# One pool of seven banks in a fused attention kernel: keys and values of a step in one block, mixing in the step of its scores, and an earlier pick of the first expert tile's rows

### Which function is being tuned?

```python
x = x + xattn(layernorm(x), ctx_1024, wq, wk, wv, wo, rel_bias)
x = x + retention_and_mlp(layernorm(x), ...)
x = x + experts(layernorm(x), w_router, b_router, w1, b1, w2, b2)

def xattn(x, ctx, wq, wk, wv, wo, rel_bias):          # B, T, D = 8, 128, 512; S = 2048; H, dh = 16, 32
    q, k, v = shape(x @ wq, T), shape(ctx @ wk, S), shape(ctx @ wv, S)
    scores = einsum('bhtd,bhsd->bhts', q, k) + compute_bias(rel_bias, T, S)
    attn = einsum('bhts,bhsd->bhtd', softmax(scores), v)
    return transpose(attn).reshape(B, T, D) @ wo

def experts(x, w_router, b_router, w1, b1, w2, b2):
    top1 = argmax(softmax(x @ w_router + b_router))
    for e in range(8):
        out += where(top1 == e, gelu(x @ w1[e] + b1[e]) @ w2[e] + b2[e], 0)
```

### Which lines change?

PSUM banks 0 to 6 become one pool in attention: a plan made in Python gives each use the bank whose last use began longest ago, and TensorE waits for that use to be read out (`wait_for`). The order on TensorE in a step becomes transposed scores, keys, values, scores, mixing; the mixing is that of the same step's transposed scores (t-16), but the first group of a batch is mixed together with the second. In the steps with t mod 16 = 2, 3, 4 (`late_values`) the values, and the output projection where there is one (t mod 16 = 3), stay behind the mixing. On VectorE `residual`, which reads the output projection, moves from the end of the step after it to the middle of its own step: behind `shift_scores`, ahead of `maxima`. On ScalarE the copy of the values moves into its own step, and the split of the context behind the copy of the keys. In the router the one-hot matrices of the first five batches are made before the last batch's logits are there, from ranks in bank 4, and TensorE picks batch 0 before the last logits, batch 1 before the counting and the rest after it.

```diff
+def late_values(t):
+    return LAG < t < LAST_T and t % (C * G) in (2, 3, 4)
+
+def bank_plan():
+    place, user = {}, {}
+    last = {at: ("none", 0) for at in range(POOL_BANKS)}
+    stamp = {at: -1 for at in range(POOL_BANKS)}
+    for t in range(STEPS):
+        main = t < LAST_T
+        ring = range(POOL_BANKS if main else RING_BANKS)
+        side = ring if main else (RING_BANKS,)
+        turn = [(("st", HG * (t - LAG) + j), ring) for j in range(HG) if 0 <= t - LAG < LAST_T]
...
+        if main:
+            turn += [(("k", t), ring)] + [(("v", t), ring)] * (not late_values(t))
...
+        i = t - WO_STEP
+        output = [(("out", i // (C * G)), side)] * (i >= 0 and i % (C * G) == 0 and i // (C * G) < B - 1)
+        if not late_values(t):
+            turn += output
+        for a in list(SCORES_EARLY.get(t, ())) + [main_scores(t)] * (FIRST_SCORES <= t <= LAST_T):
+            turn += [(("s", HG * a + j), ring) for j in range(HG)]
+        if late_values(t):
+            turn += [(("v", t), ring)] + output
...
+        for n, (key, banks) in enumerate(turn):
+            at = min(banks, key=lambda x: stamp[x])
             place[key] = at
-            user[key] = last.get(at, ("none", 0))
+            user[key] = last[at]
             last[at] = key
-            count += 1
+            stamp[at] = 64 * t + n
     return place, user
 
+def mixes(t):
+    u = t - LAG
+    if t > LAST_T:
+        return [u - 1] if u - 1 < LAST_T else []
+    if u < 0 or u % (C * G) == 0:
+        return []
+    return [u - 1, u] if u % (C * G) == 1 else [u]
...
 # VectorE, in each step
                     if t in TURN_AT:
                         low_h(TURN_AT[t])
+                    i = t - WO_STEP
+                    if i >= 0 and i % (C * G) == 0 and i // (C * G) < B - 1:
+                        residual(i // (C * G))
                     for a in SCORES_EARLY.get(t, ()):
                         maxima(a)
...
-                    i = t - WO_STEP - 1
-                    if i >= 0 and i % (C * G) == 0 and i // (C * G) < B - 1:
-                        residual(i // (C * G))
...
 # TensorE, in each step
                     if 0 <= t - LAG < LAST_T:
                         scores_turned(t - LAG)
-                    for a in SCORES_EARLY.get(t, ()):
-                        scores(a)
+                    if t in TURN_AT and t < LAST_T:
+                        turn_h(TURN_AT[t])
                     if t < LAST_T:
                         project(t, 0)
+                        if not late_values(t):
+                            project(t, 1)
...
                     if FIRST_SCORES <= t < LAST_T:
                         scores(main_scores(t))
-                    if SUM_FROM <= t - LAG - 1 < LAST_T:
-                        sum_strips(t - LAG - 1)
-                    if 0 <= t - LAG - 1 < LAST_T:
-                        mix(t - LAG - 1)
-                    i = t - TOTAL_STEP
-                    if i >= 0 and i % (C * G) < G and i // (C * G) < B - 1:
-                        sum_up(i // (C * G) * G + i % (C * G))
-                    if t < LAST_T:
+                    for u in mixes(t):
+                        if u >= SUM_FROM:
+                            sum_strips(u)
+                        mix(u)
+                    if late_values(t):
                         project(t, 1)
+                        i = t - WO_STEP
+                        if i >= 0 and i % (C * G) == 0:
+                            output(i // (C * G))
+                    i = of_batches(t, TOTAL_STEP)
+                    if i is not None and i < (B - 1) * G:
+                        sum_up(i)
...
 # router and expert phase
+                def early_spots(b0, b1):
+                    if b0 == 0:
+                        dve.wait_ge(flipped, B)
+                        step(dve.tensor_tensor(r.slot_f[:, 0:EARLY], r.slot_f[:, 0:EARLY],
+                                               bank[4][:, 0:EARLY * E].rearrange("p (b e) -> p b e", e=E)[:, :, 0], ALU.add))
+                    for b in range(b0, b1):
+                        dve.tensor_scalar(r.spot[:, b, :], r.iota, r.slot_f[:, b:b + 1], None, ALU.is_equal
+                                          ).then_inc(env["spot_done"], 1)
...
+def pick(pe, env, b):
+    spot, rows = Route(env).spot, env["z"]
+    pe.wait_ge(env["spot_done"], b + 1)
+    for c in range(DC):
+        mm = pe.matmul(env["bank"][PICK_BANK][:, c * P:(c + 1) * P], rows[:, b, c * P:(c + 1) * P], spot[:, b, :],
+                       start=(b == 0 and c == 0), stop=(b == B - 1 and c == DC - 1))
+    return mm
...
                         flip(B - 1)
+                        pe.wait_ge(down_out, B - 1)
+                        pick(pe, env, 0)
                         logits(B - 1)
...
+                pick(pe, env, 1)
                 ranks()
-                pick_first()
+                for b in range(2, B):
+                    mm = pick(pe, env, b)
+                mm.then_inc(turned, 1)
                 tile(0, 0, 0)
```

More of the change, by code:

```diff
@@ L83, in main_scores, with of_batches @@
     return min(t - 1, 2 * (t - FIRST_SCORES))
-def ring_plan():
-    place, user, last, count = {}, {}, {}, 0
-    for t in range(STEPS):
[L90 to L97, removed]
+def of_batches(t, first):
+    i = t - first
+    return i // (C * G) * G + i % (C * G) if i >= 0 and i % (C * G) < G else None
@@ new lines, in late_values @@
+def late_values(t):
[4 more added lines that the diff above has]
+    stamp = {at: -1 for at in range(POOL_BANKS)}
+    for t in range(STEPS):
+        main = t < LAST_T
+        ring = range(POOL_BANKS if main else RING_BANKS)
+        side = ring if main else (RING_BANKS,)
+        turn = [(("st", HG * (t - LAG) + j), ring) for j in range(HG) if 0 <= t - LAG < LAST_T]
+        if t in TURN_AT and main:
+            turn.append((("h", TURN_AT[t]), ring))
+        if main:
+            turn += [(("k", t), ring)] + [(("v", t), ring)] * (not late_values(t))
+        elif t - LAST_T < TAIL_JOBS:
+            turn.append((("job", t - LAST_T), (RING_BANKS + 1,)))
+        if t == 0:
+            turn.append((("table", 0), ring))
+        if t in TURN_AT and not main:
+            turn.append((("h", TURN_AT[t]), ring))
+        i = of_batches(t, SHIFT_STEP)
+        if i is not None and i < B * G:
+            turn.append((("spread", i), side))
+        if t == STD_STEP + 1:
+            turn += [(("x", b), ring) for b in range(B)]
+        if 0 <= t - Q_STEP < B:
+            turn.append((("q", t - Q_STEP), ring))
+        i = t - WO_STEP
[8 more added lines that the diff above has]
+        if i is not None and i < (B - 1) * G:
+            turn.append((("sum", i), side))
+        for n, (key, banks) in enumerate(turn):
+            at = min(banks, key=lambda x: stamp[x])
@@ L98, in ring_plan @@
             place[key] = at
-            user[key] = last.get(at, ("none", 0))
+            user[key] = last[at]
             last[at] = key
-            count += 1
+            stamp[at] = 64 * t + n
     return place, user
[L105 to L115, removed]
+POOL_BANKS = 7
+PLACE, USER = bank_plan()
+def mixes(t):
[5 more added lines that the diff above has]
+    return [u - 1, u] if u % (C * G) == 1 else [u]
@@ L133, in mixer_phase @@
     bank = env["bank"]
-    ring, misc, kv_bank, o_bank = bank[0:RING_BANKS], bank[5], bank[6], bank[7]
+    misc, o_bank = bank[5], bank[7]
     ident = env["ident"]
@@ L267, in raw_of, with home @@
             return item_raw[i][:, c, :] if i else first_raw[c]
+        def home(*key):
+            return bank[PLACE[key]]
         def h_of(h, b):
@@ L570, in high_h @@
                 def high_h(b):
-                    src = ring[RING_PLACE["h", b]] if b < LAST else misc
+                    src = home("h", b) if b < LAST else misc
                     if b == 0:
@@ L672, in _ @@
                         exponent(t - LAG)
+                    if t in TURN_AT and t < LAST_T:
+                        high_h(TURN_AT[t])
                     if t < LAST_T:
@@ L679, in _ @@
                         item_high(0, 1)
-                    if t in TURN_AT:
+                    if n < B * C - 1:
+                        high_part(n + 1, g)
+                    if t < LAST_T:
+                        keep_v(t)
+                    if t in TURN_AT and t > LAST_T:
                         high_h(TURN_AT[t])
@@ L772, in shift_scores @@
                     for j in range(HG):
[L773 removed]
+                        sc = home("st", HG * u + j)[:].rearrange("p (i t) -> p i t", i=ST)
                         dve.wait_ge(st_mm, HG * u + j + 1)
@@ L788, in maxima @@
                         h = HG * g + j
-                        sc = ring[ring_s(a, j)]
+                        sc = home("s", HG * a + j)
                         dve.wait_ge(s_mm, HG * a + j + 1)
@@ L822, in residual @@
                     dst = x_row[:] if b < LAST else x_res[:, b, :]
```

(160 more changed lines are left out.)

44 lines of the change are left out of this document (14 added, 30 removed).

### What does the profiler show before the change?

How to read it: one execution, slowest core, us unless ns; L and a number is a source line. 1 busy time by engine, 2 the same in 40 slices (tenths; PEclk the granted TensorE clock), 3 DMA queues, 4 the chain that set the end, 5 groups by cost and what they waited for, 6 DMA issues and landing times. The chain is left out here.

```text
span 1909.4 us, 41098 instructions
## 1 busy us (share of the span) xinstructions
PE 1869.7 (98%) x17256; PEld 1434.0 (75%) x17256; DVE 1105.2 (58%) x2101; ACT 818.2 (43%) x1368; POOL 903.5 (47%) x704
## 2 busy tenths in 40 slices
PE   7999999999999999999999999999999999999998
PEld 6777777677677677777677767677777787899997
DVE  4436656556656655755665756756566353555555
ACT  3224344344344344344434434555464241456664
POOL 2116677667667667677677766733450000100004
PEclk9999999999999999999999999999999999899999
DMA  6122122121212212212212211121041202899994
GB/s 218 56 89 78 29 78 62 51 79 50 62 55 69 68 57 64 74 40 70 78 35 78 73 57 51 55 96 46 24 144 39 94 0 92 324 408 361 361 364 147
DMA packets 110266, 204.18 MB, mean 107 GB/s; under 512 B 9824, under 2 KB 47504, under 8 KB 104976
## 3 DMA queue, kind: packets, MB, share of 16 engines
q1 hardware_dynamic: 108816, 197.53, 30.6%
q0 software_dynamic: 1280, 4.20, 0.7%
HBM read 187.52 MB, written 14.18 MB: 106 GB/s over the span
## 5 line engine op out<-in xcount | busy, mean ns | idle before, releaser
L447 POOL TENSOR_TENSOR arena<-arena,probT 128x512 f32<-128x512 f32 x400 | 513.2, 1283 | 235.1 <-ACT probT L538 210.4
L798 DVE TENSOR_REDUCE negm<-bank 128x1 f32<-128x512 f32 x512 | 326.9, 685 | 178.6 <-PE bank L1146 174.2
L779 DVE TENSOR_TENSOR probT<-bank,arena 128x512 f32<-128x512 f32 (+1 forms) x512 | 291.1, 615 | 216.3 <-PE bank L1158 216.3
L538 ACT ACTIVATE probT<-probT 128x1024 f32<-128x1024 f32 x256 | 271.2, 1060 | 241.9 <-DVE probT L779 229.2
L532 ACT ACTIVATE arena<-bank 128x512 f32<-128x512 f32 x128 | 76.4, 597 | 466.4 <-PE bank L1119 466.4
L423 POOL TENSOR_TENSOR h_lo<-ctx_raw,h_hi 128x512 fp32r<-128x512 f32 x124 | 160.6, 1295 | 172.8 <-ACT h_hi L515 168.5
L1176 PEld LDWEIGHTS bank<-probT,arena 128*32 128x32 f32 x4096 | 105.0, 109 | 85.6 <-ACT probT L538 83.7
L1119 PE MATMUL bank<-h_hi,w_hi 128*128 128x512 f32 x512 | 152.8, 420 | 11.3 <-ACT h_hi L515 11.3
L1158 PEld LDWEIGHTS bank<-q,k 32*128 32x128 f32 x4096 | 126.7, 187 | 49.1 <-issue 48.7
L1158 PE MATMUL bank<-q,k 32*128 32x128 f32 x4096 | 151.1, 284 | 2.6 <-DVE negm L798 2.6
L1119 PE MATMUL bank<-w_hi,h_hi 128*128 128x512 f32 x512 | 152.3, 419 | 0.0
(11 more groups left out here) (304 smaller groups left out, 2885.0 us busy)
## 6 DMA issues: line engine op xcount, KB each, us to landing
arena<-w SPq DMA_DIRECT2D x10, 4096.0 KB, 14.6
w_sb<-w SPq DMA_DIRECT2D x40, 1024.0 KB, 7.6
x_res<-bias_table SPq DMA_DIRECT2D x64, 512.0 KB, 5.0
ctx_raw<-ctxT SPq DMA_DIRECT2D x124, 256.0 KB, 3.2
slots<-arena SPq DMA_DIRECT2D x17, 256.0 KB, 3.0
arena<-down SPq DMA_DIRECT2D x11, 256.0 KB, 2.6
b_sb<-b SPq DMA_DIRECT2D x10, 256.0 KB, 7.0
arena<-slots SPq DMA_DIRECT2D x10, 256.0 KB, 6.1
```

The lines of the kernel that those rows point to most:

```text
L447: pool.tensor_tensor(total[:, g], total[:, g], part, ALU.add).then_inc(add_step, 1)
L538: act.activation(pT[:, u % 2, j:j + 2], pT[:, u % 2, j:j + 2], ACT.Exp).then_inc(exp_done, 1)
L779: dve.tensor_tensor(pT[:, u % 2, j, i0:], sc[:, i0:], shift[:, g, j].unsqueeze(1).broadcast_to([P, ST - i0, T]), ALU.add).then_inc(shifted, 1)
L798: dve.tensor_reduce(negm[:, c, h:h + 1], sc[:], AX.X, ALU.max, negate=True).then_inc(max_done, 1)
```

### How long did it take before?

| | |
|---|---|
| time, median of 3 runs | 1907.84 us (1907.4 to 1910.23) |
| the profiled execution | 1911.29 us, span 1909.4 us, granted TensorE clock 0.993 |
| TensorE matmuls busy | 1869.7 us, 98% |
| TensorE busy in 200 to 1000 us of the span | 800.0 of 800 us |
| VectorE, ScalarE, GpSimd busy | 58%, 43%, 47% |
| longest wait of TensorE after its start | 2.8 us |
| `shift_scores`, 128x512 (L779) | 0.615 us each; in steps with bias two of about 0.42 us (L778, L779) |
| `maxima`, 128x512 (L798) | 0.685 us each; in steps with bias 0.425 us for the addition (L795) ahead of it |
| exponent of two heads (L538) | 1.060 us, two in a step |
| `residual` (L823) | 0.68 us |

### What happened to the run time?

The edit cost 2.4% of the run time.

The changed kernel took 1955.03 us (median, 1953.33 to 1955.17), the kernel before 1908.53 us: ratio 1.0237, 95% interval 1.022 to 1.0253. It is slower by 46.5 us, almost twice the 24 us that were forecast, and outside the range. In the profiled executions the span went from 1909.4 to 1953.1 us.

What follows compares the result with a forecast made beforehand. TensorE was taken to bound attention, never idle from 200 to 1000 us. Savings of 21 and 5 us against waits of 25, 19 and 6 us gave +24 us: 1931 us, range 1904 to 1945 us.

Steps and rivals of the forecast that it cites:

- the sign: Whole kernel: forecast slower, 1931 us; chances slower 0.82, within 0.2% 0.05, faster 0.13.
- the cause: Where a batch begins: residual ahead of the maxima on VectorE waits for the output projection, leaving TensorE idle; +25 us.
- The wait itself: Transposed scores behind an output projection: 0.7 + 3 x 1.13, about 4.2 us of idle TensorE, six times; +25 us.
- The step that failed: Pricing of the six waits behind output projections: about 4.2 us of idle TensorE each, +25 us, with no further term.
- The saving: Attention steps with values directly after keys: one block less saves about 0.2 us in about 107 steps; -21 us.
- The waits at a batch's start: Step 0: 0.9 us for maxima; steps 2 and 3: mixing waits about 2.1 and 0.6 us; seven times, +6 and +19.
- The earlier pick: Router: five of eight batches picked in idle time, 9.7 us down to about 3.7, less 1 for extra work; -5 us.

### Why the forecast had the sign and the cause, but little more than half of the loss

**Main cause.** The kernel became slower because the residual of the output projection moved ahead of the maxima on VectorE, into the step whose last TensorE block is that projection. With the residual alone moved one step later, the changed kernel took 1916.35 instead of 1955.03 us; with the same move alone, the kernel before took 1945.88 instead of 1908.98 us. So 38.7 of the 46.5 us hang on one instruction in the order of an engine that is busy 56% of the time; the rest of the change costs 7.4 us (1916.35 against 1908.98 us). VectorE ran its instructions in program order: it sat idle 8.67 us, for the last 7.5 of them with the scores of all four maxima ready, and TensorE then waited 4.07 us for the banks of three of them, six times. The Trainium skill, PSUM — Partial Sum Buffer, section "Engine vs sequencer instructions", says that the queues of ScalarE, VectorE and GpSimd are strictly first in, first out; the trace agrees, with those 8.67 us.

**The wait itself was forecast rightly.** It was worked out as 0.7 us for the residual and three heads of maxima with bias at 1.13 us each, behind the end of the projection, and put at 4.2 us six times. The terms add up to 4.1 us; 4.07 us were measured in the waits and +4.15 us in the step, 24.9 us in all.

**The step that failed: a wait was priced as its idle time alone.** With each of the six waits the granted clock came down to 0.50, the 1.2 GHz level, where it read 1.00 before the wait. Behind the wait that ended at 827.09 us, the first four projection matmuls took 1.88 us from start to start instead of 1.03. The forecast had nothing for this; it took 1.5 to 2.9 us each time, 10.7 us together. With the residual moved one step later both went, idle time and slow matmuls: 1916 us, where idle time alone would have left about 1930. The Trainium skill, TensorE: Matmul & The Clock Gate, section "Part 1: The HAM clock gate", gives two states for this clock, 2.4 GHz busy and 1.2 GHz after idling; the readings of 1.00 and 0.50 here agree.

**The same order cost once more, unseen.** The forecast counted six output projections with a wait behind them; there is a seventh. At t = 131 the residual also stands ahead of the low parts of the retention weights (L904), whose matmuls waited for them:

```profile
1288.64 0.69 DVE L868 TENSOR_TENSOR arena<-bank,arena 128x512 f32<-128x512 f32 x1 [2.86 <-PE bank L1324]
1289.25 2.53 DVE L904 TENSOR_TENSOR w_lo<-x_res,w_hi 128x512 fp32r<-128x512 f32 x2
...
1291.84 1.63 PE L1352 MATMUL bank<-h_hi,w_hi 128*128 128x512 f32 x4 [2.13 <-DVE w_lo L904]
```

With the matmuls at the lowered clock behind it this step grew by 3.8 us; with the residual one step later it had its old length. With the same move in the kernel before, the step grew by only 1.0 us, so these 3.8 us belong to the residual together with the changed order around it.

**The saving was right for one step and counted in too many.** Keys and values in one block were forecast to save 0.2 us in 107 steps, 21 us. Steps 5 to 12 of each batch (55 steps) saved 0.22 us each, 12.1 us in all. With the residual one step later and the values also put back behind the mixing in these steps, each took its old 9.07 us again (the whole kernel 1939.09 us). Elsewhere it was eaten. In steps 13 to 15 the transposed scores now wait 0.22 us for the second maximum, because the sums take a bank of the pool too:

```profile
770.22 1.17 PE L1220 MATMUL bank<-q,k 32*128 32x128 f32 x32 [0.22 <-DVE negm L842]
```

and the steps ended 0.05 to 0.09 us longer than before. The Trainium skill, TensorEngine Tiling (Array Packing), section "Key Properties", says that a change of tiling mode drains TensorE. The timeline agrees as far as it goes: a projection group takes 1.03 us from start to start behind a block of another tiling and 0.90 to 0.92 behind another projection group, and it is 1.00 where such a block follows.

**The waits at a batch's start came, but smaller.** Forecast were 0.9 us in step 0 and 2.1 and 0.6 us in steps 2 and 3, 25 us in all. Measured were waits of 1.10 us (0.86 the first time), 1.16 us and none, 15.6 us over seven batches; steps 0 to 3 were together 14.9 us longer, with the mixing that moved from step 0 to step 1 and without the residual's part. The main error is a duration: four shifts with bias were taken as 3.36 us, four times the 0.84 us of two instructions' own times, but these overlap at their ends, and the four ran from 802.53 to 805.26 us, in 2.7 us. The sum with the exponent of 1.06 us was also written as 4.6 us where its terms give 4.4, and from the first shift to the end of the exponent step 3 measured 3.8 us (811.65 to 815.49). Step 3 had therefore no wait at all, as the two mixings of steps 2 and 3 show; in step 2 VectorE came late:

```profile
804.11 1.14 PE L1208 MATMUL bank<-k,q 32*128 32x512 f32 x8
806.40 1.08 PE L1238 MATMUL bank<-probT,arena 128*32 128x128 f32 x32 [1.16 <-ACT probT L580]
...
815.54 1.08 PE L1238 MATMUL bank<-probT,arena 128*32 128x128 f32 x32
```

**The earlier pick came out at the forecast number by luck.** Forecast were 5 us less, from five of eight batches picked in idle time, 3.7 us of picking left and 1 us of extra work. Between the last MLP matmul and the first expert tile the changed kernel is 4.8 us shorter, but only two of the eight batches are picked ahead (of the other three only the one-hot matrices are early), and 6.1 us of picking are left. That saves 3.6 us of the 9.7, not 6. What made up for it is a wait that the forecast did not name: before, the whole pick stood behind the last one-hot matrix and TensorE waited 1.85 us for it; now the pick starts 2.2 us sooner behind the start of the counting, on matrices that are already there. The counting itself began 1.0 us later, as forecast. This is read from the two traces; the pick was not run alone.

**Not forecast at all:** 2.0 us in the first sixteen steps, and 3.0 us in the end of attention and the layers behind it. Two parts are in the trace: the first transposed scores of the kernel waited 0.86 us for a maximum, at 158.6 us, and at t = 124 the transposition for the next layer, which now stands ahead of the keys, waited 1.75 us for VectorE's normalisation. What the other parts hang on was not tried.

In sum: -21 and -5 stood against +25, +19 and +6, which is +24 us. Measured in the spans were -12.1 and -4.8 against +39.4 for the residual (24.9 in the steps of the waits, 10.7 at the lowered clock, 3.8 in its seventh place), +14.9 for the batch starts and +6.3 for the rest, which is +43.7 us. So the forecast lacked 10.7 us for the clock, 8.9 us by which the saving fell short, 3.8 us for the seventh place and 6.3 us for the rest. That the batch starts cost 10 us less than forecast hid a part of this, and that was luck.

### What carries over to other kernels?

Before moving an instruction on an engine that is far from full, ask what it waits for and which ready instructions stand behind it: here 0.69 us of work held up four maxima, then three banks, then the engine that sets the time, at a price of 37 to 39 us over seven places. Price a wait of the matrix engine of some 4 us as more than its length; here the lowered clock behind it added nearly half as much again. Take the duration of a run of short instructions from their starts and not from the sum of their own times, and count a saving per step only in the steps in which no new wait can take it.

### What did the runs show of the hardware that was not expected?

The clock fell with single waits of 4.07 us in a stage that is otherwise fully busy. In the wait shown above it read 1.00 while TensorE idled, 0.99 in the first 1.1 us after it, 0.50 in the next 2.7 us, and 0.99 again from 831.5 us on. The cost differed from wait to wait, 1.5 to 2.9 us, though the waits were equal. The dear one is the wait that ended at 668.28 us: there the clock read 0.50 from 667.8 us, while TensorE still idled, to 674.5 us, about twice as long as with the others (353.8 to 357.0 us, for one):

```profile
667.80:674.50 6.70, 6.22 (x42) 5.16 (x43) 3.85 (x7) 2.11 (x2) 0.00 (x0) 0.50 0.01 2
```

Waits of 1.10 and 1.16 us in the same stage had no stretch at 0.50 behind them. With waits between these lengths it went both ways: behind 1.75 us at t = 124 the clock read 1.00 in the changed kernel and 0.50 with the residual one step later (1182.0 to 1185.3 us), and behind 2.05 us at t = 129 it read 1.00 in the changed kernel and 0.50 in the kernel before (1225.0 to 1228.2 us). Putting mixing (tiles of 32 columns) directly ahead of transposed scores (tiles of 32 rows) cost no more than putting it ahead of full-size matmuls: 1.01 us from start to start in both.
